# Unread 512-column products in TensorE's waits, and score products of eight bf16 terms on 64 rows

## The edit

It has two parts. First, TensorE issues products of 128x512 bf16 whose result nobody reads (`stream`), at five places (`keep_warm`) each time that VectorE reports a step of its chain through a semaphore (`beat`), two for each report, and three at each of the first two score tiles. They are written to banks that the next piece overwrites. Second, q and k are split into three bf16 parts, and eight of the nine products of the parts are stacked on 64 rows; each key group has its own column block, so that the keys take four blocks where they took two. The transposes are in bf16, eight a piece where four 32-bit ones were. The qkv pieces and the layout of batch 2 stand earlier.

```diff
-TERMS = 3
-STRIP = 32
+TERMS = 8
...
-        qT = [scores_in[:, a:a + 2048].bitcast(F32R).rearrange("p (u n) -> p u n", n=N) for a in (0, 5120)]
-        kT = [scores_in[:, a:a + 1024].bitcast(F32R).rearrange("p (u n) -> p u n", n=N) for a in (2048, 7168)]
+        qT = [arenaA[:, a:a + 2048].bitcast(BF16).rearrange("p (u n) -> p u n", n=N) for a in (0, 5120)]
+        kT = [arenaA[:, a:a + 1024].bitcast(BF16).rearrange("p (g n) -> p g n", n=N) for a in (2048, 7168)]
...
-            (3, 3): [("tr", 1, j) for j in range(6)], (4, 2): [("qkv", 2, 0)], (4, 4): [("qkv", 2, 1)],
-            (6, 0): [("tr", 2, 0)], (6, 2): [("tr", 2, 1)], (6, 3): [("tr", 2, 2)], (6, 4): [("tr", 2, 3)],
+            (3, 3): [("tr", 1, j) for j in range(6)], (4, 0): [("qkv", 2, 0)], (4, 1): [("qkv", 2, 1)],
+            (5, 4): [("tr", 2, 0)], (6, 0): [("tr", 2, 1)], (6, 2): [("tr", 2, 2)], (6, 4): [("tr", 2, 3)],
...
-                (4, 4): (2, 0), (5, 0): (2, 1), (5, 1): (2, 2), (5, 2): (2, 3),
+                (4, 1): (2, 0), (4, 2): (2, 1), (4, 4): (2, 2), (5, 0): (2, 3),
...
+        WARM = {
+            "norm0": ["added", "measured", "rooted"],
+            "rows": ["den", "inverse", "part1", "part2"],
+            "layout0": ["laid_q"],
+            "norm23": ["measured23", "rooted23"],
+            "layout1": ["placed", "squares1", "root1", "scaled1", "turned1"],
+        }
...
+            def stream(dst):
+
+                return nc.tensor.matmul(dst, identb[:], selb[:, 0:4, :].rearrange("p u d -> p (u d)"), start=True, stop=True)
+
+            def keep_warm(place, dst):
+
+                for name in WARM[place]:
+                    pe.wait_ge(beat_set, beat_no(name))
+                    stream(dst)
+                    stream(dst)
...
+                        for u in range(H1 // 2):
+                            two = qpack_of(b)[:, j * H1 + 2 * u:j * H1 + 2 * u + 2].rearrange("p h t d -> p (h t d)")
+                            last = nc.tensor.transpose(dst[:, u * P:(u + 1) * P], two, identb[:])
...
                 for hh, kc, bk, col in TILES[t]:
-                    strip = STRIP * (2 * (g % 2) + hh % 2)
-                    rows = slice(strip, strip + TERMS * HD)
+                    h = g * HPG + hh
+                    rows = slice(64 * (h % 2), 64 * (h % 2) + 64)
                     w = N - kc * P
-                    nc.tensor.matmul(banks[:, bk, col:col + w], kT[b % 2][rows, g // 2, kc * P:(kc + 1) * P],
-                                     qT[b % 2][rows, 2 * (g // 2) + hh // 2, kc * P:N], start=(col == 0), stop=False)
+                    nc.tensor.matmul(banks[:, bk, col:col + w], kT[b % 2][rows, g, kc * P:(kc + 1) * P],
+                                     qT[b % 2][rows, h // 2, kc * P:N], start=(col == 0), stop=False)
...
+                    if (gi, t) in ((0, 0), (0, 1)):
+                        pe.wait_ge(piece_out, piece_no("tr", 0, 5))
+                        for _ in range(3):
+                            stream(bank(7))
                     for piece in BEHIND.get((gi, t), ()):
+                        if piece in (("x", 2), ("tr", 1, 0)):
+                            pe.wait_ge(piece_out, piece_no(*piece) - 1)
+                            keep_warm("norm23" if piece[0] == "x" else "layout1", bank(7))
                         fill_piece(piece)
...
+            def pack_split(b):
+
+                beat({1: "turned1"}.get(b))
+                tA, tB = (pack_room(b)[:, i * 640:(i + 1) * 640] for i in (1, 2))
+                s1, s2, s3 = parts_of(b)
+                link(V.tensor_copy(s1, tA))
+                link(V.tensor_tensor(tB, tA, s1, ALU.subtract))
+                link(V.tensor_copy(s2, tB))
+                link(V.tensor_tensor(tA, tB, s2, ALU.subtract))
+                link(V.tensor_copy(s3, tA))
+
+            def pack_lay(b):
...
+                for part, t0, t1 in ((s1, 0, 3), (s2, 3, 6), (s3, 6, 8)):
+                    src = part[:, 0:nq * HD].rearrange("p (h o d) -> p h o d", o=1, d=HD).broadcast_to([P, nq, t1 - t0, HD])
+                    last = V.tensor_copy(qpack[:, :, t0:t1, :], src)
...
+                last.then_inc(packed, 1)
+                for j, part in enumerate((s1, s2, s3)):
+                    src = part[:, nq * HD:].rearrange("p (h o d) -> p h o d", o=1, d=HD)
+                    m = len(range(j, TERMS, 3))
+                    tick(V.tensor_copy(kpack[:, :, 0, j:TERMS:3, :], src.broadcast_to([P, CPB * G1, m, HD])))
+                sync()
+                V.tensor_copy(kpack[:, :, 1].rearrange("p h t d -> p h (t d)"),
+                              kpack[:, :, 0].rearrange("p h t d -> p h (t d)")).then_inc(packed, 1)
```

## What the kernel has to compute

```python
xn = _layernorm(x)
x = x + L0_attn(xn) + L0_ffn(xn)          # linear attention, top-1 of 8 experts
xn = _layernorm(x)
x = x + L1_attn(xn) + L1_ffn(xn)          # causal attention, top-2 of 8 experts
...
# L1_attn: 16 query heads, 4 key groups, 8 columns a head
q = _rope(_l2_qk_norm(q)); k = _rope(_l2_qk_norm(k))
scores = einsum('bhqd,bhkd->bhqk', q, k) / sqrt(8)
attn = softmax(where(causal, scores, -1e30))
out = einsum('bhqk,bhkd->bhqd', attn, v)
```

## The kernel as it stood

| | |
|---|---|
| median of 3 runs | 522.08 us (521.12 to 522.49) |
| the profiled execution | 523.79 us, span 522.0 us |
| busy: TensorE, VectorE, ScalarE, GpSimd | 443.6, 305.2, 234.1, 141.2 us |
| mean granted clock of TensorE | 0.904 |
| chain that ended last, by engine | TensorE 63%, VectorE 28%, ScalarE 3% |
| chain on TensorE alone, with the pieces x of batches 2 and 3 and the logits | 277.37 to 300.55 us |
| chain on VectorE, with expert placement and the layout of batch 1 | 300.91 to 319.35 us |
| L852, exponential of 1,024 columns, ScalarE | 80 times, 1,034 ns |

### One profiled run, no edit

One profiled execution on the slowest core, in us unless ns is written; L12 is line 12 of the kernel. 1 busy time (PEld: TensorE's weight loads), 2 busy tenths in 40 slices (PEclk: granted clock), 3 DMA queues, 4 the chain that ended last, 5 costly groups with the idle time before them and its releaser, 6 DMA issues.

```text
span 522.0 us, 9473 instructions
## 1 busy us (share of the span) xinstructions
PE 443.6 (85%) x3189; PEld 315.0 (60%) x3193; DVE 305.2 (58%) x894; ACT 234.1 (45%) x404; POOL 141.2 (27%) x134
## 2 busy tenths in 40 slices
PE   0897999899989999859777974959899998959995
PEld 0777769587676668539434633525588875525553
DVE  5930667787805666999992385260287773460081
ACT  2361340511535550540652333726765655528873
POOL 1200000007511003786090027770000000777000
PEclk9998999999999999989795566967999998879998
DMA  9990000001102221000402001110022231111011
GB/s 259 363 335 0 1 1 1 1 1 45 57 1 59 78 62 36 19 22 22 162 0 82 2 11 50 52 47 26 20 77 82 83 86 33 52 50 52 11 50 33
DMA packets 38710, 31.62 MB, mean 61 GB/s; under 512 B 4240, under 2 KB 36368, under 8 KB 38416
## 3 DMA queue, kind: packets, MB, share of 16 engines
q1 hardware_dynamic: 32656, 22.20, 13.6%
q0 software_dynamic: 3072, 6.30, 4.2%
q10 hardware_dynamic: 2944, 2.59, 1.6%
HBM read 18.75 MB, written 12.32 MB: 60 GB/s over the span
## 4 chain that ended last, share of the span: by engine, by line
PE 63%; DVE 28%; ACT 3%; issue 3%; DMA 2%; ACTq 0%; DVEq 0%
PE ps L1136 8%; PE ps L876 7%; PE ps L495 6%; PE ps L1118 6%; PE ps L478 5%; PE ps L472 4%; PE ps L1121 4%; PE ps L1048 3%; PE ps L1101 3%; PE ps L487 3%; DVE nt L1242 2%; DMA arenaA<-in_wfc 2%; DVE arenaA L1539 2%; PE ps L1148 2%; PE ps L1003 2%
## 5 line engine op out<-in xcount | busy, mean ns | idle before, releaser
L852 ACT ACTIVATE arenaA<-ps 128x1024 f32<-128x1024 f32 x80 | 80.5, 1034 | 57.4 <-PE ps L1121 57.0
L653 POOL DMA_INDIRECT xs<-sorted_y,slot x32 | 32.7, 1023 | 140.9 <-DMA sorted_y<-yb 132.2
L760 ACT ACTIVATE arenaA<-ps 128x1024 f32<-128x1024 f32 x32 | 32.8, 1026 | 69.9 <-PE ps L876 69.9
L1136 PE MATMUL ps<-arenaA,arenaC 128*32 128x256 f32 (+2 forms) x640 | 56.7, 454 | 0.0
L1118 PE MATMUL ps<-scores_in 24*128 24x512 f32 (+3 forms) x256 | 46.9, 427 | 4.2 <-ACT arenaA L852 1.8
L495 PEld LDWEIGHTS ps<-experts,aT 128*128 128x128 f32 x248 | 34.7, 190 | 20.1 <-issue 18.6
L647 POOL DMA_INDIRECT sorted_x<-xn,slot x32 | 33.5, 1047 | 44.2 <-DVE slot L1355 34.8
L545 DVE TENSOR_TENSOR act<-sg,ps 128x256 f32<-128x256 f32 x62 | 26.1, 421 | 32.8 <-ACT sg L415 31.9
L1586 DVE RECIPROCAL rsum<-ps 128x16 f32<-128x16 f32 x16 | 4.1, 257 | 69.5 <-PE ps L1148 69.5
L647 POOL DMA_INDIRECT sorted_x<-xs,slot x16 | 15.8, 985 | 105.2 <-DVE xs L1545 100.6
L495 PE MATMUL ps<-experts,aT 128*128 x248 | 39.2, 280 | 2.5 <-ACT aT L419 2.5
(11 more groups left out here) (217 smaller groups left out, 844.6 us busy)
## 6 DMA issues: line engine op xcount, KB each, us to landing
xb<-sorted_x SPq DMA_DIRECT2D x62, 64.0 KB, 1.8
sorted_y<-yb SPq DMA_DIRECT2D x62, 64.0 KB, 1.6
experts<-in_experts SPq DMA_DIRECT2D x1, 3072.0 KB, 19.3
sorted_x<-zero SPq DMA_DIRECT2D x1, 2496.0 KB, 23.9
experts<-in_experts SPq DMA_DIRECT2D x1, 2048.0 KB, 8.5
sorted_x<-zero SPq DMA_DIRECT2D x1, 1472.0 KB, 16.7
x<-in_x SPq DMA_DIRECT2D x4, 256.0 KB, 6.3
experts<-in_experts SPq DMA_DIRECT2D x1, 1024.0 KB, 5.4
```

The source lines that it names most:

```text
L653: pool.indirect_dma_start(out=dst(c), out_offset=None, in_=y_dr[l][:, :], in_offset=bass.IndirectOffsetOnAxis(slot[l + k][:, c:c + 1], 0)) ...
L760: nc.scalar.activation(dst, pair_banks(n), fn).then_inc(unit_out, 1)
L852: nc.scalar.activation(pT[:, n % 4, :].rearrange("p (a n) -> p a n", a=2), pair_banks(n), ACT.Exp, scale=float(1.0 / np.sqrt(np.float32(HD ...
L1136: last = nc.tensor.matmul(bank(4 + gi % 2)[VW * hh:VW * hh + VW, q0:q1], v9[:, b * CPB + kc, g, :], pT[:, (gi * NT + t) % 4, c0:c0 + q1 - q0],
```

## On the chip

Run time went down by 0.61%.

The kernel after took 519.06 us (median of 20 executions) against 522.93 us of the kernel before in the same rounds. The ratio is 0.9939, 95% interval 0.9917 to 0.9962: about 3.2 us less. The profiled execution had a span of 517.2 us against 522.0 us, and a mean granted clock of 0.937 against 0.904.

The account below looks back on a forecast made before the run. VectorE and TensorE were taken to set the end in turns, TensorE at half clock after its waits. With 15 us saved and 11 us added, net about 4 to 6 us less, it predicted 517 us, range 505 to 528 us.

Parts of the forecast that it names:

- its largest term: TensorE alone carrying the chain from 277.37 to 300.55 us: kept warm by the streams, these 23.2 us lose about 9.
- 15 us saved and 11 us added: Saved: 9, 3 and perhaps 3 us in cold TensorE stretches; added: about 9.7 us layout, 2.5 evictions, about 1.5 given back.
- The score products themselves cost what they did: Score products on TensorE: no change in their own cost; four took 0.44 us at full clock, 0.72 us in cold stretches.
- Kept warm by the streams, these 23.2 us lose about 9: From 277.37 to 300.55 us, where TensorE alone carries the chain: the streams keep it warm, about 9 us saved.
- The danger that the prediction named: Strongest way to the other side: streams too sparse, clock falls as before, all longer layout paid, about 531 us; slower 0.28.
- 64 rows for a sooner clock: From 347 to 360 us, without streams: 64 rows instead of 24 let the clock rise sooner, at best 5 us, counted 3.
- The longer layout: VectorE's split and laying out: some 4 us more per batch, fully on the path in batches 0 and 1, together about 9.7.
- 1.7 was said: Batch 3, where the split alone precedes the wait of TensorE: 1.7 us of the longer layout on the path.
- Batch 2 was to pay for itself by starting earlier: Layout of batch 2: its earlier start about pays for its growth, so no cost was counted.
- The transposes and evictions of batch 1: ScalarE's six evictions in batch 1 grow from 0.61 to 1.03 us: 2.5 us, about 1.5 given back by quicker 16-bit transposes.

## Looking back

### Why the prediction was right in its sum and wrong in its cause

The change was forecast at 517 us, faster, and took 519.06 us against 522.93 us. The gain is there, but its largest term was credited to the wrong part. That the sum came out so close is luck: 15 us saved and 11 us added were forecast, the chains show about 17 and 12, and the savings come with the score products, which the forecast had left at their cost.

**The main cause** is the score products. Two heads' products on separate rows of the array now run side by side: 1,024 columns in 0.33 us at full clock, less than the 0.43 us that one column at a time needs at 2.4 GHz, where the 32-bit products, on separate rows too, took 0.44 us. With q and k rounded to 16 bits by the same evictions in the kernel before, nothing else changed, the time fell by 13.1 us (ratio 0.975, 0.9704 to 0.9797). With both heads' 16-bit products on the same rows (one strip of 32) it rose by 2.4%, and the same columns took 0.54 us. The Trainium skill's page "TensorE: Matmul & The Clock Gate", Part 3 on packing small matmuls, says that products on separate row groups run concurrently. The 0.33 us of the 16-bit products agrees with it; the 0.44 us of the 32-bit ones shows no such overlap at full clock, and there the measurement decides.

**"The score products themselves cost what they did"** is the step that failed first. It was read from the columns, and the time per column fell by a quarter. What went with it is the clock: with 32-bit products TensorE was fully busy at 0.50 from 280 to 300 us and from 350 to 355 us; with the 16-bit products alone in the kernel before, the granted clock was 1.00 from 295 to 300 us and from 350 to 355 us. The clock has its own share of the gain: the 32 products of the logits in that stretch, which the change leaves as they are, took 5.36 us where they took 6.93. How the 13.1 us divide between shorter products and a higher clock is not shown.

**"Kept warm by the streams, these 23.2 us lose about 9"** failed too. The stretch, in which TensorE alone carries the chain behind the normed batches 2 and 3, took 17.5 us where it took 23.5, 6.1 less, and the streams (the unread products) have no part in it: without them the kernel took 520.25 us (ratio 0.9942, against 0.9939 with them), and that stretch 16.0 us. Put into the kernel before alone, they made it slower (1.0074), and the clock stayed at 0.50 behind them. They do hold it in one place: between 220 and 225 us it was granted in full with them and at 0.66 without, but VectorE, busy for 4.7 of those 5 us, sets the end there. In the wait for the layout of batch 1 their pairs stood 1 to 4 us apart and the clock was 0.50 from 310 to 320 us. The danger that the prediction named, streams too sparse to hold the clock, was real; the time did not follow, since the gain came from elsewhere.

**64 rows for a sooner clock**, counted with 3 us for the work behind the wait for the layout of batch 2, was not the reason either. The clock did come back there (0.99 against 0.50 from 350 to 355 us), but 16-bit products on 24 rows bring it back as well and gain 13.1 us; in the kernel after, contracting only 24 of the 64 rows left the stretch behind the normed batches at 15.8 us.

**The longer layout** of q and k on VectorE was sized well and placed too kindly. Forecast were 4 us for each batch. For batch 1, from the end of the rotation to q laid out it is 5.3 us (316.17 to 321.48) against 1.5 before, 3.8 more, a division of 0.6 us that now falls into it among them. The page "VectorE: DVE Perf Modes" of the Trainium skill, in its walkthrough of "Mode 2×_2P", says that a copy of 32-bit values can use both read ports while an operation of two tensors can't; over 640 columns a copy took 0.50 us and a subtraction 0.84, which agrees. Batches 0, 1 and 3 paid about as forecast (the stretches that hold the first two grew by 3.8 and 4.4 us, and the third by 1.9 where 1.7 was said). Batch 2 was to pay for itself by starting earlier; the stretch up to its wait grew by 2.2 us instead, and with its steps at the old places the kernel took the same 519.04 us. The transposes and evictions of batch 1 added 1.8 us on the path where 1.0 net was forecast: 1.5 us were to come back from quicker 16-bit transposes, but eight of them take 1.05 us at half clock, as four 32-bit ones did.

**The ledger**, in ratios to the kernel before: 16-bit products alone 0.975; the kernel after with the second and third parts left out 0.9804; the kernel after 0.9939. If the 16-bit products gain as much in the kernel after as in the kernel before, which no run shows by itself, about 13.1 us are gained, about 7.1 go into the split, and about 2.8 into the wider layout, the evictions and the rest. The second ratio has an interval of 0.9697 to 0.9912, so the two costs are shown in their sum (9.9 us) better than one by one.

### What to carry to other kernels

Before a clock is bought with unread products, look whether the work that runs at half clock can run side by side on separate row strips in 16 bits: here that alone gave 13.1 us, at the price of the lower parts of q and k, and the unread products gave nothing that could be measured. Splitting 32-bit values into 16-bit parts buys this with elementwise work; where that chain is what the matrix engine waits for, it ate, with the wider layout and the evictions, about three quarters of the gain. A stretch that is fully busy at half clock is to be read by what the engine does per column, not by how busy it is.

### What the runs showed that was not expected

- A fully busy TensorE can stay at 1.2 GHz: at 0.50 from 280 to 300 us with 5.00 of every 5 us busy, in a stretch that holds 32-bit score products on 24 rows.
- 32-bit products on two strips overlap a little at half clock (0.72 us for 1,024 columns, where one column at a time at 1.2 GHz takes 0.85), and show no overlap at full clock (0.44 against 0.43). 16-bit ones overlap at both (0.54 and 0.33).
- Pairs of unread 512-column products, 1 to 4 us apart, left the clock at 0.50 from 310 to 320 us.
- The unread products alone made the kernel before 0.74% slower. In the profiled executions 1.1 of 5.3 us is a later start of the normed batches, and 3.2 come after the last unread product, where the clock rose later; why stays open.
